# Scaling the attention squares over several slots, and reordering the first tile's transposes and its first block boundary

### What does this kernel compute?

```python
# 33 embedding rows per batch row (tables looked up by ids), batch 512, dimension 128
row, col = np.triu_indices(33, k=1)                       # 528 pairs
inner = x[:, row] * x[:, col]
fm = relu(einsum('bpd,ad->bpa', inner, attn_W) + attn_b)
scores = einsum('ba,bpa->bp', gnn_feature, fm)
attn = softmax(scores, axis=1)
attn_output = einsum('bp,bpd->bd', attn, inner) * 100.0
z = concatenate([gnn_feature, attn_output], axis=1)
h = concatenate([z, gnn_feature], axis=1)                 # then three dense layers, 512, 256, 1
```

### What does the change do?

The scaling is cut into three parts (two for tiles after the first, whose third part is empty), and they are done one per slot, in slots 4, 5 and 6 of the next tile (24 and 25 for u = 3), behind the low part of the slot and no longer ahead of it; the maximum is moved behind the low part as well. In the first tile, the transposes of a slot stand behind its split products and the copies of them behind its last relu. Where the first block meets the second, slot 3 is finished (low part, split products, relu) before the products of slot 4. Ahead of slot 0, the first three groups go to three PSUM banks, the staging copies go ahead of the plain copies, and one more filling matmul runs behind the third group.

```diff
+SCALES = 3
-            def softmax_scale(u):
-                dve.wait_ge(s_exp, u + 1)
-                nc.vector.reciprocal(inv_total[:, :], total[:, :]).then_inc(s_inv, 1)
-                dve.wait_ge(s_inv, u + 1)
-                if u > 0:
-                    dve.wait_ge(s_square_out, 16 * u)
-                    scaled(wrapped, ring_end).then_inc(s_band, 1)
-                    dve.wait_ge(s_band, u)
-                    scaled(band, expd[:, :].rearrange("p (s i) -> p s i", i=FIELDS)).then_inc(s_square, 1)
-                    return
...
+            def softmax_scale(u, part):
+                if part == 0:
+                    dve.wait_ge(s_exp, u + 1)
+                    nc.vector.reciprocal(inv_total[:, :], total[:, :]).then_inc(s_inv, 1)
+                    dve.wait_ge(s_inv, u + 1)
+                if u == 0:
+                    (scaled_ring_ends, scaled_rings, scaled_crosses)[part]()
+                elif part == 0:
+                    dve.wait_ge(s_square_out, 16 * u)
+                    scaled(wrapped, ring_end).then_inc(s_band, 1)
+                elif part == 1:
+                    dve.wait_ge(s_band, u)
+                    scaled(band, expd[:, :].rearrange("p (s i) -> p s i", i=FIELDS)).then_inc(s_square, 1)
...
             for n in range(ALL):
                 t, k = place(n)
-                if n + AHEAD < ALL:
+                seam = n + AHEAD == BEGIN0[1]
+                if n + AHEAD < ALL and not seam:
                     product(n + AHEAD)
-                if t > 0 and k == 2:
-                    softmax_max(t - 1)
-                if t > 0 and k == 4:
-                    softmax_scale(t - 1)
-                if t == TILES - 1 and k == CUT + 2:
-                    softmax_max(t)
-                if t == TILES - 1 and k == CUT + 4:
-                    softmax_scale(t)
                 if k - 1 in Y_SLOTS[t] and y_event(t, k - 1)[1] % 2 == 1:
                     y_sum(*y_event(t, k - 1))
                 if n + 1 < ALL:
                     low_part(n + 1)
+                if seam:
+                    product(n + AHEAD)
+                if t > 0 and k == 2:
+                    softmax_max(t - 1)
+                if t > 0 and k - 4 in range(SCALES):
+                    softmax_scale(t - 1, k - 4)
+                if t == TILES - 1 and k == CUT + 2:
+                    softmax_max(t)
+                if t == TILES - 1 and k - CUT - 4 in range(SCALES):
+                    softmax_scale(t, k - CUT - 4)
                 if k in Y_SLOTS[t]:
                     y_products(*y_event(t, k))
...
             # ScalarE
             for g in range(BEFORE):
                 act.wait_ge(s_xpose, g + 2)
-                first_copy(g, XBANKS + g % 2)
+                stage_copy(g, XBANKS + g)
+                if g == 0:
+                    first_copy(g, XBANKS + g)
+            for g in range(1, BEFORE):
+                first_copy(g, XBANKS + g)
...
-                if n + 1 < ALL:
+                seam = n + 1 == BEGIN0[1]
+                if n + 1 < ALL and not seam:
                     high_part(n + 1)
                     relu_x(n + 1)
...
-                if t == 0 and k in P_SLOTS:
-                    g = BEFORE + P_SLOTS.index(k)
-                    act.wait_ge(s_xpose, g + 2)
-                    first_copy(g, AUX)
...
                 relu_y(n)
+                if t == 0 and k in P_SLOTS:
+                    g = BEFORE + P_SLOTS.index(k)
+                    act.wait_ge(s_xpose, g + 2)
+                    stage_copy(g, AUX)
+                    first_copy(g, AUX)
+                if seam:
+                    high_part(n + 1)
+                    relu_x(n + 1)
...
             # TensorE
             for g in range(BEFORE):
-                if g >= 2:
-                    pe.wait_ge(s_copied, g)
-                first_transposes(g, XBANKS + g % 2)
+                first_transposes(g, XBANKS + g)
                 if g != 1:
-                    keep_busy(2 - g // 2)
+                    keep_busy(2)
...
-                if n + 1 < ALL:
+                seam = n + 1 == BEGIN0[1]
+                if n + 1 < ALL and not seam:
                     direct(n + 1)
-                if t == 0 and k in P_SLOTS:
-                    aux_free(t, k)
-                    first_transposes(BEFORE + P_SLOTS.index(k), AUX)
...
                 split(n)
+                if t == 0 and k in P_SLOTS:
+                    aux_free(t, k)
+                    first_transposes(BEFORE + P_SLOTS.index(k), AUX)
+                if seam:
+                    direct(n + 1)
```

More of the change, by code:

```diff
@@ L524, in scaled, with scaled_ring_ends @@
                 return nc.vector.tensor_scalar(dst, pairs, inv_total[:, 0:1], 100.0, ALU.mult, ALU.mult)
-            def softmax_scale(u):
-                dve.wait_ge(s_exp, u + 1)
-                nc.vector.reciprocal(inv_total[:, :], total[:, :]).then_inc(s_inv, 1)
-                dve.wait_ge(s_inv, u + 1)
-                if u > 0:
-                    dve.wait_ge(s_square_out, 16 * u)
-                    scaled(wrapped, ring_end).then_inc(s_band, 1)
-                    dve.wait_ge(s_band, u)
-                    scaled(band, expd[:, :].rearrange("p (s i) -> p s i", i=FIELDS)).then_inc(s_square, 1)
-                    return
+            rings = ((COLS0[0], RINGLET, 0), (COLS0[1], RINGLET, SMALL), (COLS0[4], RING, SIDE))
+            def scaled_ring_ends():
                 lane, soft_lane = [SQUARE0_COLS, 128], [2 * PAIRS, 128]
-                rings = ((COLS0[0], RINGLET, 0), (COLS0[1], RINGLET, SMALL), (COLS0[4], RING, SIDE))
                 for first, n, i in rings:
@@ L546, in softmax_scale, with scaled_rings @@
                         .then_inc(s_fold0, 1)
+            def scaled_rings():
+                lane, soft_lane = [SQUARE0_COLS, 128], [2 * PAIRS, 128]
                 for r, (first, n, i) in enumerate(rings):
@@ L551, in softmax_scale, with scaled_crosses @@
                            AP(tensor=soft, offset=first, ap=[soft_lane, [n, h], [1, n]])).then_inc(s_fold0, 1)
+            def scaled_crosses():
+                lane, soft_lane = [SQUARE0_COLS, 128], [2 * PAIRS, 128]
                 dve.wait_ge(s_fold0, 2 * len(rings))
@@ L585, in _ @@
             softmax_max(TILES)
-            softmax_scale(TILES)
+            for part in range(SCALES):
+                softmax_scale(TILES, part)
             def tail_products(j):
@@ L619, in _, with stage_copy @@
         def _(act):
-            def first_copy(g, bank):
+            def stage_copy(g, bank):
                 f, n = GROUPS0[g]
@@ L635, in first_copy @@
                         .then_inc(s_stage, 1)
+            def first_copy(g, bank):
+                f, n = GROUPS0[g]
+                src = pp[:, bank, 0:n * TILE].rearrange("p (f b) -> p b f", b=TILE)
                 dst = AP(tensor=emb[0], offset=f, ap=[[TILE * WIDE, 128], [WIDE, TILE], [1, n]])
@@ L817, in _ @@
             for g in range(BEFORE):
-                if g >= 2:
-                    pe.wait_ge(s_copied, g)
-                first_transposes(g, XBANKS + g % 2)
+                first_transposes(g, XBANKS + g)
                 if g != 1:
-                    keep_busy(2 - g // 2)
+                    keep_busy(2)
             pe.wait_ge(s_split_w, 3)
-            pe.wait_ge(s_copied, 1 + BEFORE)
+            pe.wait_ge(s_copied, 1)
             def direct(n):
@@ L841, in split @@
                 pe.wait_ge(s_high, n + 1)
+                if n == 0:
+                    pe.wait_ge(s_copied, 1 + BEFORE)
                 wait(pe, s_reluy_first, n)
```

### What does the profiler show before the change?

How to read it: one execution, slowest core, us unless ns; L and a number is a source line. 1 busy time by engine, 2 the same in 40 slices (tenths; PEclk the granted TensorE clock), 3 DMA queues, 4 the chain that set the end, 5 groups by cost and what they waited for, 6 DMA issues and landing times.

```text
span 621.2 us, 12414 instructions
## 1 busy us (share of the span) xinstructions
PE 600.6 (97%) x4995; PEld 443.3 (71%) x4995; DVE 567.9 (91%) x361; ACT 520.3 (84%) x646; POOL 226.6 (36%) x143
## 2 busy tenths in 40 slices
PE   3789999999999999999999999999999999999998
PEld 2679888877776777777766777777766777765765
DVE  3599999999999999999999999999999999999943
ACT  2879999999998898888898889978898878788641
POOL 6784788847888478888000000000000000000000
PEclk9899999999999999999999999999999999999999
DMA  2113111130114423121302000010002511002200
GB/s 64 43 40 153 33 33 34 35 153 23 32 34 111 161 60 73 33 67 31 141 0 79 22 22 23 22 44 1 2 1 70 165 43 43 22 1 87 64 36 14
DMA packets 44237, 32.86 MB, mean 53 GB/s; under 512 B 22867, under 2 KB 40534, under 8 KB 43670
## 3 DMA queue, kind: packets, MB, share of 16 engines
q1 hardware_dynamic: 39382, 15.03, 9.5%
q0 software_dynamic: 4800, 17.05, 8.6%
HBM read 20.98 MB, written 11.08 MB: 52 GB/s over the span
## 4 chain that ended last, share of the span: by engine, by line
PE 70%; DVE 14%; issue 12%; ACT 2%; POOL 1%; DMA 1%; DVEq 0%; ACTq 0%
PE pp L849 30%; PE pp L834 16%; PE pp L882 14%; DVE low L476 8%; DVE prod L433 4%; PE pp L892 4%; PE pp L800 2%; PE pp L925 1%; POOL rows L382 1%; PE pp L941 1%; DVE zT L502 1%; ACT fm L697 1%; PE pp L808 1%; DVE neg_max L516 0%; ACT high L689 0%
## 5 line engine op out<-in xcount | busy, mean ns | idle before, releaser
L697 ACT ACTIVATE fm<-pp,attn_b_sb 128x512 f32<-128x512 f32 (+9 forms) x396 | 313.8, 835 | 69.5 <-PE pp L849 45.9
L433 DVE TENSOR_TENSOR prod<-emb 128x2112 f32<-128x2112 f32 (+5 forms) x140 | 302.8, 2168 | 23.0 <-ACT emb L629 9.4
L476 DVE TENSOR_TENSOR low<-prod,high 128x1536 fp32r<-128x1536 f32 (+3 forms) x132 | 220.8, 1673 | 8.7 <-ACT high L689 7.9
L398 POOL DMA_INDIRECT rows<-in_tbl_dram,ids_sb x99 | 180.8, 1826 | 51.2 <-issue 29.3
L689 ACT ACTIVATE high<-prod 128x1536 fp32r<-128x1536 f32 (+3 forms) x132 | 189.2, 1433 | 2.5 <-DVE prod L433 2.4
L849 PE MATMUL pp<-high,w_hi 128*128 128x512 f32 (+3 forms) x396 | 172.5, 436 | 0.6 <-ACT fm L697 0.6
L834 PE MATMUL pp<-prod,wT 128*128 128x288 f32 (+5 forms) x528 | 160.8, 427 | 5.8 <-DVE prod L433 4.8
L849 PE MATMUL pp<-low,w_hi 128*128 128x512 f32 (+3 forms) x396 | 151.5, 383 | 0.3 <-DVE low L476 0.3
L849 PE MATMUL pp<-high,w_lo 128*128 128x512 f32 (+3 forms) x396 | 150.8, 381 | 0.0
L882 PE MATMUL pp<-fm,diag 128*32 128x264 f32 (+4 forms) x2816 | 129.5, 329 | 1.4 <-issue 1.3
L834 PEld LDWEIGHTS pp<-prod,wT 128*128 128x128 f32 x528 | 94.0, 190 | 51.5 <-issue 25.4
(11 more groups left out here) (74 smaller groups left out, 150.6 us busy)
## 6 DMA issues: line engine op xcount, KB each, us to landing
rows_scratch<-rows POOLq DMA_DIRECT2D x4, 2048.0 KB, 7.3
yrows<-rows_scratch SPq DMA_DIRECT2D x29, 256.0 KB
rows<-in_tbl_dram,ids_sb POOLq DMA_INDIRECT x132, 3.3
square_scratch<-square SPq DMA_DIRECT2D x4, 528.0 KB, 2.7
ymat<-square_scratch SPq DMA_DIRECT2D x116, 16.0 KB
rows<-in_W_top_dram SPq DMA_DIRECT2D x1, 768.0 KB, 5.3
emb<-rows_scratch SPq DMA_DIRECT2D x1, 768.0 KB, 8.5
square_scratch<-ytmp SPq DMA_DIRECT2D x1, 512.0 KB, 3.9
```

What stands on the lines that cost most here:

```text
L398: pool.indirect_dma_start(out=rows[:, f, :], out_offset=None, in_=tables[f], in_offset=bass.IndirectOffsetOnAxis(ap=ids_sb[:, t, f:f + 1], ...
L433: return nc.vector.tensor_tensor(o, a, b, ALU.mult)
L476: nc.vector.tensor_tensor(low[:, s, 0:YBANKS * sh.ycols].rearrange("p (c g i) -> p c g i", c=YBANKS, g=sh.rows), split_pairs(n), high[:, s ...
L697: return nc.scalar.activation(dst, src, ACT.Relu, bias=attn_b_sb[:, 0:1])
```

### How long did it take before?

| What | Value |
|---|---|
| Median of 3 runs (lowest, highest) | 623.21 us (622.01, 624.05) |
| The profiled execution: its time, its span | 623.02 us, 621.2 us |
| PE, DVE, ACT busy | 600.6 (97%), 567.9 (91%), 520.3 us (84%) |
| Granted TensorE clock, mean | 0.997 of full |
| Square of 528 KB to DRAM, issue to landing | 2.7 us (median) |
| Blocks of 48 KB back from the square, issue to landing | 2.3 us (median) |

### What did the forecast say?

TensorE was taken to set the time from about 46 us on; 3.0 us lost less 0.8 gained, the start at zero, made 2.2, taken as 2.0: 625.2 us, range 622.4 to 627.0.

### Faster or slower?

The edit hardly moved the run time (+0.36%).

The changed kernel takes 625.16 us (median of 7 runs, 624.35 to 625.80), the kernel before 622.77 us in the same comparison (7 runs, 622.01 to 624.05). The ratio is 1.0036, 95% interval 1.0027 to 1.0046: slower by 2.4 us. The profiled execution has a span of 623.7 us, against 621.2.

What follows compares the result with a forecast made beforehand.

Steps and rivals of the forecast that it cites:

- The cause of the loss: Last tile, slot 27: TensorE stands some 3 us before the multiplication, waiting for the square of u = 3; nothing regains it.
- The way of the square: Last tile, u = 3: square finished near 569.7 us, plus 8.15 us to landing, so data at 577.9.
- What the spreading gains: Four slots holding the scaling: of TensorE's 1.9 us of waits for products, 1.2 outside the last tile's stall, 0.8 counted.
- The first tile: Start, slot 4's products: a low part (0.95 us) fills VectorE's 2.81 us wait, copies move later; zero, give or take 0.8.

### Why was the prediction right, and where two of its terms were wrong?

**The cause of the loss.** The prediction said that the square of u = 3, the scores of slots 0 to 19 of the last tile, would be finished one slot later, and that its way through DRAM would then end after TensorE had reached the multiplication of slot 27. That is what happened, and it is the main cause. In the changed kernel TensorE waits 3.61 us for these blocks; with this one scaling done whole in slot 24, behind the low part, and all the rest of the change in place, there is no wait and the kernel takes 620.11 us, 0.4% faster than before (ratio 0.9958, 0.9941 to 0.9974); with this one scaling split and nothing else changed it takes 626.63 us, 0.7% slower (1.0066, 1.0048 to 1.0084).

**The way of the square.** The prediction had the square finished near 569.7 us, behind one more product and low part. It was done at 567.70, with VectorE 1.9 us ahead of the kernel before at that place, so this step held within 0.1 us. The way from there was counted as 5.85 us from the finished square to the last issue of the loads, read from the timeline of before, and 2.3 us to landing, borrowed from another load of blocks: 8.15 us. Measured: from 567.70 to 575.83, 8.13 us. The way to the last issue took 5.85 or 5.86 us in every profile; that the landing agreed to 0.03 us is partly luck, since with this one scaling split and nothing else changed it took 1.91 us, not 2.27. The wait was 3.6 us and not 3.0 because TensorE came to it 2.6 us earlier than in the kernel before (572.22 against 574.85), and the square was done only 2.0 us earlier than reckoned.

**What the wait drags behind it.** The prediction had no term for the clock. Behind the idle 3.6 us the granted clock fell to 0.50, and with the wait filled by four extra matmuls it stayed at 1.00 and the products behind the wait took 1.59 us less. The Trainium skill, page "TensorE: Matmul & The Clock Gate", section "Why this matters for your kernels", says that a long enough idle gap between bursts of matmuls takes the clock back to its half rate. The trace agrees, with 0.50 from 578 to 580 us, though the clock on record was still 1.00 in the gap itself. This term was missing.

**What the spreading gains.** The prediction counted 0.8 us in three tiles, by the recorded waits of TensorE for products, 1.2 of 1.9 us. Measured: 0.73, 0.63 and 0.61 us, 1.97 in all, and 1.96 and 1.97 us in the two other kernels that keep the spreading there (the one with u = 3 whole, and the one with the wait filled). Taking the recorded waits as a ceiling was the mistake. In the second tile the record says 0.47 us. But these are TensorE's direct products of two neighbouring slots there, in the kernel before (start us, us, engine):

```profile
187.12 1.45 PE L834 MATMUL pp<-prod,wT 128*128 128x348 f32 x4
...
190.94 1.45 PE L834 MATMUL pp<-prod,wT 128*128 128x348 f32 x4 [0.47 <-DVE prod L433]
```

and in the changed kernel:

```profile
187.24 1.45 PE L861 MATMUL pp<-prod,wT 128*128 128x348 f32 x4
...
190.44 1.34 PE L861 MATMUL pp<-prod,wT 128*128 128x348 f32 x4
```

From one to the next passed 3.82 us with the wait and 3.20 without, so 0.62 were lost there, and 0.11 more on the direct products behind the wait (1.45 us against 1.34). The ends of matmuls are modelled, so part of a wait can lie hidden under the last one. Most of the gain seems to come from the cut and not from the order alone: for u = 3, the scaling set whole behind the low part brought the direct products of slot 27 forward by 0.32 us, and cut in two by 0.97. For the other tiles no run parts the two.

**The first tile.** It was counted as zero, give or take 0.8. From the starts of ScalarE's high parts, the changed kernel is 0.1 us late behind the first tile, and with the first tile's change alone the kernel took 622.73 us, ratio 0.9994 (0.9984 to 1.0003). The start of one profiled execution differs from another's by 1.0 us with the same first tile as before and by up to 1.8 us with the new one, so a few tenths either way stay unsettled.

**The sum.** Forecast: 3.0 lost and 0.8 gained, with a little taken off: 2.0 us. Measured in the two profiles, by the starts of ScalarE's high parts: 0.12 lost in the first tile, 1.97 gained in three tiles, and 4.31 lost from slot 25 to slot 30 of the last tile, with the end of the last wait for products already set against it, as the prediction did. That is 2.46 us. The 4.31 are the wait of 3.6 and the half clock of 1.6 less 0.9 that TensorE gained in the slots ahead of the wait. So the sign and the mechanism were right, and the time was met in part by luck: the loss was sized 1.3 us too small and the gain 1.2 us too small, and the forecast added its 2.0 us to a median of 623.21 us, where the kernel before took 622.77 in the comparison and the measured loss is 2.4.

### What carries over to other kernels?

Before a producer is moved later, follow what it feeds to the next engine that reads it, with every step's duration from the trace: here the spreading was sound for three squares (for u = 2 the margin was down to some 0.2 us: last issue at 482.03, multiplication at 484.49, where landing took 2.27 us in slot 27) and cost some 5 us for the fourth (625.16 us with it cut, 620.11 with it whole), whose reader stood a slot or two nearer. Spread work where its reader is far off and leave it whole where it is near. The recorded waits of TensorE fell short of what a late operand cost here (0.47 against 0.73 us); the distance between the starts of the same matmuls, with and without the wait, gives the cost.

### What did the runs show of the hardware that was not expected?

The half clock came after the wait and not in it: 1.00 from 572 to 576 us, when TensorE stood, then 0.83, 0.50 and 0.82 in the next three windows of 2 us, when it worked; 3.6 us of idle time were followed by 1.59 us of loss on the products. The start shows the same: from 20 to 24 us the granted clock was 0.57 in the kernel before and 0.62 with only u = 3 split, and 1.00 in the four kernels with the new first tile, which has one more filling matmul behind the third group. TensorE was busy 1.99 and 2.03 us from 16 to 20 us in the former, and 2.79 to 2.94 in the latter. No gain from this was seen at the end: with the new first tile alone the kernel took 622.73 us, 0.9994 of before (0.9984 to 1.0003). Why it is lost on the way was not tested.
